# Binary-weight signs turned as byte pairs, and GpSimd's long operations given to VectorE

### What is the reference?

```python
def _layernorm(x, axis=-1, eps=1e-05):
    m = jnp.mean(x, axis=axis, keepdims=True)
    v = jnp.var(x, axis=axis, keepdims=True)
    return (x - m) / jnp.sqrt(v + eps)

# x (4, 1024, 2048), ctx (4, 64, 2048), weight_real (2048, 2048), bias (2048,), float32
def attention(query, key):
    e = softmax(einsum('bqd,bkd->bqk', query, key), axis=-1)
    return einsum('bqk,bkd->bqd', e, key)

def ffn(x, weight_real, bias):
    alpha = jnp.mean(jnp.abs(weight_real), axis=1, keepdims=True)
    return einsum('bsi,oi->bso', x, alpha * jnp.sign(weight_real)) + bias

x = x + tanh(g_xattn[0]) * attention(_layernorm(x), ctx)
x = x + tanh(g_ffn[0]) * ffn(_layernorm(x), weight_real, bias)
```

### What was edited?

The signs are written by ScalarE as 8-bit floats. Byte e of pair i of a group k holds the sign of input feature 256k + 128e + i. Two such bytes are handled as one 16-bit number by the transposes and by the copies back from PSUM, so 8 transposes serve a block of weights and one call of `turn_w` serves two blocks. The products read every second byte of a pair row. The ring of sign blocks has four slots in place of two. GpSimd's bias additions, its S1 to S4, T1 and N4 go to VectorE, with the same operands. The normalised 1024-wide rows of the first layer norm, made by VectorE until now, are made by ScalarE for all tiles after the first, and the high part is copied from them. The orders of all engines' calls are rearranged; the orders are left out here.

```diff
-    RX, RW, RN, RA = 6, 4, 3, 4
+    RX, RW, RN, RA, RS = 6, 4, 3, 4, 4
-        wsign = sb("wsign", [P, ND, DO], F8)
+        wsign = sb("wsign", [P, HALF, DO], F16)
-        sg = sb("sg", [P, 2, D], F16)
+        sg = sb("sg", [P, RS, HALF, P], F16)
...
+        def signs(ap, inputs):
+            return ap.bitcast(F8).rearrange("p (k n e) -> p k n e", k=inputs // 2, e=2)
+        w8 = signs(wsign[:, :, :].rearrange("p k n -> p (k n)"), ND)
+        sg8 = [signs(sg[:, i].rearrange("p k n -> p (k n)"), ND) for i in range(RS)]
...
 # ScalarE
+        ROWS_DVE = 1
             def direct_high_q(u, h):
...
-                direct_high("q", u, h, r1, nm1)
+                if u < ROWS_DVE:
+                    direct_high("q", u, h, r1, nm1)
+                else:
+                    act.wait_ge(low_set, nat("q", u, 0) + 1 if h else nat("q", u - 1, 1) + 1)
+                    nc.scalar.activation(xn_q[:, :], xr[:, u % RX, half(h)], ACT.Identity, bias=nm1[:, :],
+                                         scale=r1[:, :]).then_inc(xn1_set, 1)
+                    act.wait_ge(xn1_set, 2 * u + h + 1)
+                    high("q", u, h, xn_q[:, :])
             def sign(w):
...
-                nc.scalar.activation(sg[:, w % 2, :], w_stage[w % RW], ACT.Sign).then_inc(w_signed, 1)
+                nc.scalar.activation(sg8[w % RS].rearrange("p k i e -> p k e i"),
+                                     w_stage[w % RW].rearrange("p (k e i) -> p k e i", e=2, i=P),
+                                     ACT.Sign, saturate=False).then_inc(w_signed, 1)
-            def take_w(w):
+            def take_w(j):
...
-                nc.scalar.activation(wsign[:, 0:HALF, block(w)], turn_ps[0].rearrange("p (a b) -> p a b", b=P), ACT.Copy,
-                                     saturate=False).then_inc(out_act, 1)
+                nc.scalar.copy(wsign[:, :, block(2 * j)], turn_ps[0].rearrange("p (a b) -> p a b", b=P)).then_inc(out_act, 1)
 # VectorE (all of these were nc.gpsimd with the same operands)
+            def add_bias(u):
...
+                nc.vector.tensor_tensor(xr[:, r, :], xr[:, r, :], bias_b[:, :], ALU.add).then_inc(x1b_set, 1)
+            def make_s3(p):
...
+                nc.vector.tensor_tensor(rows_a("S3"), rows_a("A11"), xn_b[:, half(0)], ALU.subtract).then_inc(s_set, 1)
+            # make_s1, make_s2, make_s4, make_t1 and make_n4 in the same way
 # TensorE
             def turn_w(j):
...
                 for h in range(2):
+                    w = 2 * j + h
...
                     for b in range(HALF):
-                        last = nc.tensor.transpose(turn_ps[h][:, block(b)], sg[:, w % 2, block(HALF * h + b)], ident16[:, :])
+                        last = nc.tensor.transpose(turn_ps[h][:, block(b)], sg[:, w % RS, b, :], ident16[:, :])
...
-                                                wsign[:, k, chunk(n)], start=(k == 0 and part == 0),
+                                                w8[:, k // 2, chunk(n), k % 2], start=(k == 0 and part == 0),
...
-                                                RIGHT[j][:, k, chunk(n)], start=(first and k == 0 and part == 0),
+                                                RIGHT[j][:, k // 2, chunk(n), k % 2], start=(first and k == 0 and part == 0),
```

More of the change, by code:

```diff
@@ L218, in flamingo_gated_kernel @@
         alpha_in = snap_b[:, 0, :].rearrange("p (a b) -> p a b", a=GROUP)
[L220 to L223, removed]
+        def signs(ap, inputs):
+            return ap.bitcast(F8).rearrange("p (k n e) -> p k n e", k=inputs // 2, e=2)
+        w8 = signs(wsign[:, :, :].rearrange("p k n -> p (k n)"), ND)
+        sg8 = [signs(sg[:, i].rearrange("p k n -> p (k n)"), ND) for i in range(RS)]
+        b11, b12 = w8[:, 0:HALF // 2, 0:DH], w8[:, 0:HALF // 2, DH:DO]
+        b21, b22 = w8[:, HALF // 2:HALF, 0:DH], w8[:, HALF // 2:HALF, DH:DO]
+        t1, t2 = [signs(spare[:, i, :], HALF) for i in range(2)]
+        n4 = signs(sg[:, :, :, :].rearrange("p a k n -> p (a k n)"), HALF)
         t3 = b12
@@ L431, in _ @@
             load_keys(0)
+            load_w(0)
             load_gates()
-            load_w(0)
+            load_w(1)
             load_x(1)
+            load_w(2)
+            load_w(3)
+            load_w(4)
             load_x(2)
[L436 to L439, removed]
+            load_x(3)
             turn_q(1, 0)
@@ L442, in _ @@
             turn_q(1, 1)
[L443 to L449 removed]
+            load_w(7)
+            load_w(6)
+            turn_q(2, 0)
+            turn_q(2, 1)
+            load_w(8)
+            load_bias()
+            load_w(9)
+            load_x(4)
+            turn_x1(1, 0)
             turn_q(3, 0)
[L451 to L453 removed]
             turn_x1(1, 1)
[L455 removed]
             load_w(10)
             load_w(11)
+            turn_q(3, 1)
+            load_w(13)
+            turn_x1(2, 0)
             load_w(12)
[L459 to L462, removed]
             turn_x1(2, 1)
@@ L465, in _ @@
             load_w(15)
+            turn_q(4, 0)
             load_x(5)
+            turn_q(4, 1)
             turn_q(5, 0)
-            load_keys(1)
[L469 to L474, removed]
+            turn_q(5, 1)
+            store(0)
+            turn_x1(3, 0)
+            load_x(6)
+            turn_x1(3, 1)
+            store(1)
+            load_keys(1)
             load_x(7)
@@ L524, in _ @@
                     turn_a(p, "A22")
+                    load_x(f + 1)
                     turn_a(p, "S4")
+                    turn_q(f, 0)
+                    turn_q(f, 1)
+                    turn_a(p + 1, "A11")
+                    turn_keys(KEYS_PERIOD[p])
+                    turn_a(p + 1, "A12")
+                    store(f - 4)
+                    turn_a(p + 1, "S3")
+                    load_x(f + 2)
+                elif p - 1 in KEYS_PERIOD:
+                    turn_q(f - 1, 0)
+                    turn_a(p, "S2")
+                    turn_q(f - 1, 1)
+                    store(f - 5)
+                    turn_a(p, "S1")
                     load_x(f + 1)
+                    turn_q(f, 0)
                     turn_q(f, 1)
-                    turn_q(f, 0)
-                    turn_keys(KEYS_PERIOD[p])
+                    turn_a(p, "A22")
+                    turn_a(p, "S4")
+                    turn_q(f + 1, 0)
+                    turn_q(f + 1, 1)
                     turn_a(p + 1, "A11")
@@ L563, in _ @@
                     turn_a(p, "S4")
+                    if p + 2 in KEYS_PERIOD:
+                        load_keys(KEYS_PERIOD[p + 2])
+                    if more:
+                        turn_a(p + 1, "A11")
                     if later:
@@ L567, in _ @@
                     if more:
[L568 to L571, removed]
+                        turn_a(p + 1, "A12")
                         store(f - 4)
                         turn_a(p + 1, "S3")
-                        turn_a(p + 1, "A12")
                     if f + 2 < NT:
@@ L952, in _ @@
             direct_high_q(0, 0)
-            tanh_gates()
             direct_high_q(0, 1)
             high_keys(0)
+            sign(0)
             take_q(0, 0)
-            sign(0)
+            sum_abs(0)
             take_keys(0)
-            sum_abs(0)
+            sign(1)
+            take_keys(1)
+            sign(2)
+            tanh_gates()
+            direct_high_q(1, 0)
             take_q(0, 1)
-            direct_high_q(1, 0)
-            take_keys(1)
+            sum_abs(1)
             direct_high_q(1, 1)
-            sign(1)
-            sum_abs(1)
-            sign(2)
+            sign(3)
+            exp(0)
             take_w(0)
-            direct_high_q(2, 0)
-            take_w(1)
-            direct_high_q(2, 1)
-            exp(0)
-            sign(3)
             copy_pt(0)
@@ L975, in _ @@
             sum_abs(3)
+            direct_high_q(2, 0)
+            sign(5)
+            direct_high_q(2, 1)
+            take_w(1)
             exp(1)
+            direct_high_x1(0, 0)
+            sum_abs(4)
+            copy_pt(1)
+            sum_rows1(3)
+            direct_high_x1(0, 1)
             take_w(2)
-            sum_rows1(3)
-            copy_pt(1)
             square_rows1(3)
-            take_w(3)
-            direct_high_x1(0, 0)
-            sign(5)
-            direct_high_q(3, 0)
-            sum_abs(4)
-            take_x1(0, 0)
-            direct_high_x1(0, 1)
+            sign(6)
+            direct_high_q(3, 0)
+            sign(7)
+            take_x1(0, 0)
+            normalise2(1)
+            exp(2)
+            high_x1(1, 0)
+            copy_pt(2)
+            take_w(3)
+            sum_abs(6)
+            take_x1(0, 1)
+            high_x1(1, 1)
+            sign(8)
+            sum_abs(7)
+            sign(9)
             direct_high_q(3, 1)
             take_w(4)
-            sign(6)
-            take_w(5)
-            exp(2)
-            normalise2(1)
-            take_x1(0, 1)
-            high_x1(1, 0)
-            sign(7)
-            take_w(6)
```

(250 more changed lines are left out.)

792 lines of the change are left out of this document (325 added, 467 removed), and 15 rows, old and new, of tables (NAT, TURNS).

### What does the profiler show before the change?

One profiled execution on the slowest core, in us unless ns is written; L12 is line 12 of the kernel. 1 busy time (PEld: TensorE's weight loads), 2 busy tenths in 40 slices (PEclk: granted clock), 3 DMA queues, 4 the chain that ended last, 5 costly groups with the idle time before them and its releaser, 6 DMA issues. The chain is left out here.

```text
span 1069.7 us, 14506 instructions
## 1 busy us (share of the span) xinstructions
PE 962.0 (90%) x5329; PEld 473.1 (44%) x5329; DVE 919.8 (86%) x1191; ACT 503.8 (47%) x563; POOL 459.9 (43%) x360
## 2 busy tenths in 40 slices
PE   2678989994988899979989999979989999999998
PEld 2444544451444345443445445443445445454443
DVE  6989979899989989868888989869888989898774
ACT  4997850541645363443636363543636364542220
POOL 1115434645252543536542453536541453645340
PEclk9679989998999999989999999989999999999999
DMA  9877644764786688947887698956887596966363
GB/s 324 235 207 230 145 105 78 212 138 118 128 212 146 133 209 181 232 79 167 172 220 150 134 221 178 229 87 152 182 212 161 125 231 138 221 134 138 79 138 98
DMA packets 365141, 178.67 MB, mean 167 GB/s; under 512 B 353424, under 2 KB 353424, under 8 KB 354448
## 3 DMA queue, kind: packets, MB, share of 16 engines
q1 hardware_dynamic: 365072, 177.76, 70.9%
HBM read 55.58 MB, written 33.55 MB: 83 GB/s over the span
## 5 line engine op out<-in xcount | busy, mean ns | idle before, releaser
L1918 PE MATMUL y_ps<-wsign,ring_a 128*128 128x512 fp8e4 x1792 | 409.4, 383 | 6.5 <-DVE snap_a L1340 6.3
L1918 PEld LDWEIGHTS y_ps<-wsign,ring_a 128*128 128x128 f16 x1792 | 175.3, 99 | 222.2 <-issue 13.3
L1918 PE MATMUL y_ps<-spare,ring_a 128*128 128x512 fp8e4 x896 | 204.7, 383 | 16.2 <-ACT snap_b L950 16.2
L642 POOL TENSOR_TENSOR xr<-xr,bias_b 128x2048 f32<-128x2048 f32 x32 | 151.0, 4731 | 7.0 <-ACT xn_b L862 4.4
L1918 PEld LDWEIGHTS y_ps<-spare,ring_a 128*128 128x128 f16 x896 | 87.7, 99 | 123.3 <-issue 22.5
L1309 DVE SCALAR_TENSOR_TENSOR xr<-c_ps,coef,xr 128x512 f32<-128x512 f32 x128 | 95.6, 746 | 43.0 <-PE c_ps L1866 42.0
L1234 DVE TENSOR_TENSOR natural<-xn_a,natural 128x1024 f16<-128x1024 f32 x78 | 94.3, 1220 | 26.1 <-ACT natural L825 25.9
L825 ACT ACTIVATE natural<-xn_a 128x1024 f16<-128x1024 f32 x76 | 78.8, 1051 | 46.8 <-POOL xn_a L660 20.6
L1918 PE MATMUL y_ps<-sg,ring_a 128*128 128x512 fp8e4 x448 | 99.4, 379 | 0.0
L1866 PE MATMUL c_ps<-kd,pt 128*128 128x512 f16 x256 | 79.9, 395 | 21.6 <-DVE xr L1309 17.2
L830 ACT ACTIVATE natural<-xr,nm,r 128x1024 f16<-128x1024 f32 x66 | 80.4, 1236 | 30.8 <-POOL nm L634 18.2
(11 more groups left out here) (114 smaller groups left out, 1238.9 us busy)
## 6 DMA issues: line engine op xcount, KB each, us to landing
xr<-in_x_dram SPq DMA_DIRECT2D x32, 1024.0 KB, 5.8
out_dram<-xr SPq DMA_DIRECT2D x30, 1024.0 KB, 4.7
spare<-n_L_ffn_weight_real_dram SPq DMA_DIRECT2D x8, 1024.0 KB, 6.1
ctx_f<-in_ctx_dram SPq DMA_DIRECT2D x8, 512.0 KB, 6.7
xr<-n_L_ffn_weight_real_dram SPq DMA_DIRECT2D x4, 1024.0 KB, 6.2
ctx_f<-n_L_ffn_weight_real_dram SPq DMA_DIRECT2D x4, 1024.0 KB, 6.8
out_dram<-xr SPq DMA_DIRECT2D x8, 256.0 KB, 2.2
ring_a<-natural SPq DMA_TRANSPOSE x102, 4.5
```

Of the source, the lines that this page charges most:

```text
L642: nc.gpsimd.tensor_tensor(xr[:, r, :], xr[:, r, :], bias_b[:, :], ALU.add).then_inc(x1b_set, 1)
L1918: last = nc.tensor.matmul(y_ps[:, BANKS[j] + n, :], ring_a[:, slot_a(p, j), part, k, :], RIGHT[j][:, k, chunk(n)], start=(first and k == 0 ...
```

### What were the times without the change?

| What | Value |
|---|---|
| Time, median of 3 runs | 1073.44 us |
| Profiled execution: its own time, its span | 1071.58 us, 1069.7 us |
| TensorE (PE) busy | 962.0 us, 90% |
| VectorE (DVE) busy | 919.8 us, 86% |
| ScalarE (ACT) busy | 503.8 us, 47% |
| GpSimd (POOL) busy | 459.9 us, 43% |
| Mean granted clock of TensorE | 0.963 |

### What happened to the run time?

New time over old: 0.9447, so faster.

The changed kernel takes 1013.01 us (median of 4 runs, 1012.6 to 1014.41) for 1072.46 us before, on the same chips: a ratio of 0.9447, with a 95% interval of 0.9427 to 0.9467, so 59 us less.

A forecast was written before the change was run, and what follows sets the result against it. TensorE, busy 962 of 1069.7 us, bounds most of the run, with VectorE at 920 close behind. 1073 less 9 (sign transposes), 15 (TensorE idle time) and 3 (start) gives 1046 us, range 1026 to 1071.

The forecast's parts named there:

- The direction: Closing odds: faster by over 0.3% 0.82, within 0.3% 0.06, slower 0.12.
- the stretch of VectorE's work by GpSimd's: VectorE additions of 0.69 us undisturbed take 1.10 on average beside GpSimd's 4.7 us operations; 100 to 130 us returned.
- the sum: Closing sum for the whole kernel: 1073 - 9 - 15 - 3 = 1046 us.
- VectorE's work: On VectorE: 158 us added, 51 and about 13 given up, 100 to 130 returned; about 890 to 910 us.
- one group of additions: On VectorE: 84 additions lose 0.40 us each, 34 us; the group is about a third of such work.
- TensorE's idle time, the step that failed: On TensorE: shorter chains for probabilities and block sums close some 15 us of idle time, the start perhaps 3 more.
- slower rival: VectorE's long additions are slow for another reason than GpSimd, nothing is returned: near 1100 us; slower given 0.12.
- The signs: On TensorE: 128 of 256 sign transposes go, 9 us.
- Reading every second byte: TensorE's reading of every second byte might stall, 4%; doubled signs' matmuls would cost hundreds of microseconds.
- Normalised rows to ScalarE: VectorE gives up 61 row normalisations, 51 us; ScalarE's extra 60 us fits into its idle half.

The follow-up runs named there:

- the 1132 us kernel: Kernel before with all 92 long GpSimd operations on VectorE, each right behind the call making its input, bias additions at period end: 1131.9 us.

### Why the change gave more than was forecast

The forecast was 1046 us, in a range of 1026 to 1071; 1013 us were measured. The direction was right, and so was the stretch of VectorE's work by GpSimd's. What the places of the calls do to TensorE's waits was missing, and the sum was too small.

**The main cause.** The gain comes mainly from taking 318 us of long operations off GpSimd (32 bias additions, 56 sums and differences of row blocks, 4 sign combinations), which had stretched VectorE's work by about 142 us, together with lists of calls in which the moved operations stand where no engine waits for the call behind them. Neither alone gave a gain in any kernel that was run. Work added on GpSimd whose result nobody uses, 114.6 us of it, made the changed kernel 77.5 us slower, with VectorE's busy time up by 78.7 us, while ScalarE's waits for GpSimd stayed at 98.7 us for 100.9. But the move alone, into the old lists, gave 1131.9 us, 59.5 us slower than before, with no stretch left; and the changed kernel with only the sums and bias additions placed in VectorE's list by the same rule took 1074.0 us, as much as the kernel before. The new lists with that work on GpSimd took 1136.2 us.

| | long operations on GpSimd | on VectorE |
|---|---|---|
| old lists | 1072 us | 1132 us, 1115 with the bias additions brought forward |
| new lists | 1136 us (block sums and bias only) | 1013 us, 1074 with the calls placed by the rule of the 1132 us kernel |

The lower row has also the normalised rows on ScalarE and the paired signs, worth 14.7 and 10.7 us in the changed kernel, so a difference between the rows is not the lists' alone.

Point by point:

- *VectorE's work.* Forecast: 158 us of moved work added, 51 (rows) and 13 (sign evictions) given up, 100 to 130 returned because nothing is stretched any more, 890 to 910 us in the end. Measured: 158.4, 51.7 (62 rows, not the 61 of the forecast), 13.8, and 142 returned, 870.4 us. The durations read from a neighbouring shape (2.3 us for 2048 elements, 1.2 for 1024) were right (2.27 and 1.22). The returned time was estimated from one group of additions, taken as a third of all such work; the small operations of the probabilities (983 ns for 185 ns, 32 times: 25 us) and the splits of `xn_b` into 16-bit parts (1690 for 1207 ns, 28 times: 13 us) are stretch too.
- *TensorE's idle time, the step that failed.* The forecast let shorter chains for the probabilities and the block sums close "some 15 us" of TensorE's idle time, and the start 3 more. Measured: 34.0 us in the phase of the half-size products, 4.5 us ahead of it, 38.5 for 18. The 15 us were given no working; what had been worked out was VectorE's sum, and the time doesn't hang on that. In the old kernel with the rows made by ScalarE, VectorE was busy 866 us and the time was 1102.6 us; with the long operations moved, 939 us and 1131.9; in the changed kernel with the rows back on VectorE, 918 us and 1027.7. What counts is which VectorE call stands ahead of the one that TensorE waits for: with both bias additions (4.5 us) ahead of the call that frees the PSUM bank for TensorE's next product, TensorE waited 46.9 us for that call in the old lists and 39.0 us in the new ones. The forecast never looked at the lists, though they were most of the diff; a move placed badly (1132 us) would have been its slower rival, and a larger one than the 1100 us that it named.
- *The clock.* No term of the forecast's sum. Less waiting went with a granted clock of 1.00 instead of 0.98 in the phase of the half-size products, and the same matmuls took 12.3 us less. The other way round, TensorE's busy time was 981.7 us for 962.0 with the long operations moved into the old lists (mean granted clock 0.952 for 0.963). So the 58.9 us by which the span is shorter are 38.5 us of TensorE's idle time, 12.3 us of its busy time in this phase, and 8.1 us of its busy time before it.
- *The signs.* Forecast: 9 us of transposes. Measured: 8.1 us (18.8 to 10.7). With turning and eviction both done twice, the changed kernel took 10.7 us more. Right.
- *Reading every second byte.* Given 4% to stall. It cost nothing: half of the matmuls of 512 columns took 379 ns or less before and after, their mean was 380 for 383 ns. The Trainium skill, SBUF — State Buffer, Door 1: The DMA port swizzle, says that accesses within one 16-byte line go at full bandwidth and that two of them in a line are enough; by that rule, the trace agrees.
- *Normalised rows to ScalarE.* Forecast: fits into its idle half. In the new lists it is worth 14.7 us. Put alone into the old kernel it costs 30 us, and VectorE, which comes to the low 16-bit parts before ScalarE has made the high ones, stands idle 69 us ahead of them for 4. Idle time of an engine isn't room unless it lies where the result is due in time.
- *The slower rival*, nothing returned and 1100 us, is refuted: the 84 additions of 512 elements whose mean had been 1095 ns take 691 to 693 ns, all of them.

Left open: how the gain of the new lists divides among the engines. Only VectorE's list was tested by itself (61 us for 88 calls), and in the old lists only two ways of placing the moved calls.

### What carries over to other kernels?

Find operations whose longest time is a multiple of their median and see whether GpSimd is at work in just those spans; if so, count the stretch of the whole engine by setting every group to its undisturbed time, small groups too. When work moves from one in-order engine to another, its sum says little: for each long call in the new list ask which engine waits for the call behind it, and forecast a range that has the badly placed case in it. Here the same calls on the same engine were worth 59 us or nothing.

### What did the runs show of the hardware?

- A VectorE operation with both inputs in SBUF waits for GpSimd's at work: 128x512 additions of 0.69 us took up to 4.89 us, while GpSimd's own 128x1024 operations were stretched too (3.21 us on average, 2.35 at the shortest). Those with one input in PSUM (0.68 us) and the reductions (0.28 us) in the same stretch were untouched. Nor is an operation with a single SBUF input always safe: in the kernel before, the scaling of the probabilities (a TENSOR_SCALAR from SBUF to SBUF) took 0.98 us on average and up to 7.36 us, and never over 0.20 us in the changed kernel. The Trainium skill, SBUF — State Buffer, Who interferes with whom, states it so: a VectorE instruction with two SBUF inputs contends with a GpSimd instruction that reads SBUF, one with at most one doesn't outside its 2-port modes, which TENSOR_SCALAR can enter. By that rule, the trace agrees.
- The price is large: 114.6 us of GpSimd work that nobody needed cost the kernel 77.5 us.
- GpSimd takes 1.7 to 2.1 times VectorE's time for the same operation: 4.73 for 2.27 us on 128x2048 floats, 7.47 for 4.41 us on 128x4096 8-bit floats.
- ScalarE writes signs as 8-bit floats into every second byte at the pace of 16-bit ones side by side: 1.91 us for 128x2048 both times.
